# Unread products of the identity on TensorE at the beginnings of three stages

## The edit

Before the turns in the first and third stage, between them and behind the first gate product, and at three places at the beginning of attention, TensorE multiplies the identity (read as bfloat16) with itself, 512 columns wide, into a bank that nobody reads then. The identity's load moves from SyncE's queue, where it was second behind the first block of tokens, to the head of ScalarE's. One wait is new: in attention TensorE waits for the high parts of the first queries ahead of the last group of such products.

```diff
+    def warm(self, pe, bank, count):
+        tile = self["ident"].bitcast(BF16)
+        for _ in range(count):
+            pe.matmul(bank[:].rearrange("p (a k) -> p a k", a=2), tile[:, 0:P],
+                      tile.unsqueeze(1).broadcast_to([P, 2, 2 * P]), start=True, stop=True)
...
+WARM_FIRST, WARM_BETWEEN, WARM_BLOCK = 14, 5, 3
...
     def sync(sp):
         sp.dma_start(X[0][:], x_v[:, rows(0), :]).then_inc(x_loaded[0], 16)
-        con.load_ident(sp)
...
+        con.load_ident(act)
         nm.root(act, 0)
...
         pe.wait_ge(con.ident_loaded, 16)
+        con.warm(pe, p.BANKS[7], WARM_FIRST)
         turn(0)
+        con.warm(pe, p.BANKS[7], WARM_BETWEEN)
         turn(1)
+        con.warm(pe, p.BANKS[7], WARM_BETWEEN)
         pe.wait_ge(gate_split, 4)
...
             logits(b)
+            if b < 1:
+                con.warm(pe, p.BANKS[7], WARM_BLOCK)
             if b + 2 < NB:
                 turn(b + 2)
...
+            con.warm(pe, OB, 2 * WARM_FIRST)
             for c in range(DC):
                 x_turn(0, c)
+            con.warm(pe, OB, WARM_FIRST // 2)
             pe.wait_ge(sem["w_lo"], 2)
             for g in range(DC):
                 project(0, 0, g, S[g])
...
             for c in range(DC):
                 x_turn(1, c)
+            pe.wait_ge(sem["q_hi"], DC)
+            con.warm(pe, S[1], WARM_FIRST)
             for i in range(2):
                 scores(0, 0, 0, 0, i)
```

More of the change, by code:

```diff
@@ L56, in __init__, with load_ident @@
             self[n] = self.tiles[n][:]
[L57 to L61, removed]
+        self.asked = self.ident_asked = False
+    def load_ident(self, act):
+        if not self.ident_asked:
+            act.dma_start(self.tiles["ident"][:], self.sources["ident"]).then_inc(self.ident_loaded, 16)
+        self.ident_asked = True
+    def warm(self, pe, bank, count):
[3 more added lines that the diff above has]
+                      tile.unsqueeze(1).broadcast_to([P, 2, 2 * P]), start=True, stop=True)
     def load_rest(self, sp):
```

## What the kernel has to compute

```python
def ffn(h):                                   # h: (tokens, 256)
    scores = softmax(h @ gate_w.T).T
    weight, idx = top_k(scores, 512)
    xg = h[idx]
    y = (gelu(xg @ Wg) * (xg @ Wu)) @ Wd      # one set of weights an expert
    out = zeros_like(h).at[idx].add(y * weight)
    return out + (gelu(h @ Sg.T) * (h @ Su.T)) @ Sd.T
def attn(h):                                  # q, k, v projections with biases, chunks of 128
    intra = softmax(q @ k.T * scale) @ v      # within a chunk
    inter = softmax(causal(q @ k_means.T * scale)) @ v_means
    return (intra + inter) @ wo.T + bo
x = x + 0.5 * ffn(layernorm(x))
x = x + attn(layernorm(x))
x = x + 0.5 * ffn(layernorm(x))
```

## The kernel as it stood

| what | before |
|---|---|
| time, median of 3 runs | 2046.24 us (2042.23 to 2049.35) |
| time of the profiled execution | 2046.31 us |
| its span in the profile | 2044.5 us |
| TensorE products busy | 1890.4 us (92%), 12,348 products |
| VectorE busy | 1471.1 us (72%) |
| ScalarE busy | 775.8 us (38%) |
| mean granted clock of TensorE | 0.977 |
| TensorE's idle time ahead of its first product in the first, second and third stage | 11.05, 23.71 and 13.97 us |

### One profiled run, no edit

How to read it: one execution, slowest core, us unless ns; L and a number is a source line. 1 busy time by engine, 2 the same in 40 slices (tenths; PEclk the granted TensorE clock), 3 DMA queues, 4 the chain that set the end, 5 groups by cost and what they waited for, 6 DMA issues and landing times. The chain is left out here.

```text
span 2044.5 us, 35624 instructions
## 1 busy us (share of the span) xinstructions
PE 1890.4 (92%) x12348; PEld 1667.7 (82%) x12348; DVE 1471.1 (72%) x2996; ACT 775.8 (38%) x1356; POOL 456.2 (22%) x353
## 2 busy tenths in 40 slices
PE   5999999999999994799999995999999999999996
PEld 4888888888888884699899984787888888888885
DVE  6675877778777773777777656676687777877773
ACT  6333333333333331344444434533333333333331
POOL 0001232333323333011111110001133232332322
PEclk9999999999999997899999997999999999999998
DMA  7423454444544433734444405513444454444541
GB/s 232 109 39 66 110 127 113 116 118 108 128 109 116 120 85 75 184 108 131 142 138 118 116 28 176 160 25 70 102 106 128 106 121 120 107 126 105 123 110 21
DMA packets 154285, 227.07 MB, mean 111 GB/s; under 512 B 23876, under 2 KB 102212, under 8 KB 153924
## 3 DMA queue, kind: packets, MB, share of 16 engines
q1 hardware_dynamic: 120724, 182.50, 30.7%
q0 software_dynamic: 33024, 43.01, 12.7%
q10 hardware_dynamic: 432, 0.20, 0.1%
HBM read 170.07 MB, written 63.44 MB: 114 GB/s over the span
## 5 line engine op out<-in xcount | busy, mean ns | idle before, releaser
L117 PE MATMUL f_bank<-f_xth,f_w_part 128*128 128x512 f32 x2560 | 865.8, 397 | 0.0
L117 PEld LDWEIGHTS f_bank<-f_w_part,f_h_part 128*128 128x128 f32 x3840 | 500.4, 189 | 74.6 <-DVE f_h_part L376 38.9
L117 PEld LDWEIGHTS f_bank<-f_xth,f_w_part 128*128 128x128 f32 x2560 | 481.4, 188 | 97.2
L117 PE MATMUL f_bank<-f_w_part,f_h_part 128*128 128x256 f32 x3840 | 518.6, 285 | 31.1 <-DVE f_h_part L376 28.1
L117 PE MATMUL f_bank<-f_xtl,f_w_part 128*128 128x512 f32 x1280 | 503.6, 393 | 0.0
L353 ACT ACTIVATE f_x_or_hidden<-f_bank 128x512 f32<-128x512 f32 x320 | 192.1, 600 | 671.7 <-PE f_bank L117 671.6
L360 DVE TENSOR_TENSOR f_x_or_hidden<-f_x_or_hidden,f_bank 128x512 f32<-128x512 f32 x320 | 218.9, 684 | 260.6 <-ACT f_x_or_hidden L353 152.6
L117 PEld LDWEIGHTS f_bank<-f_xtl,f_w_part 128*128 128x128 f32 x1280 | 240.7, 188 | 37.8
L923 DVE TENSOR_TENSOR f_w_part<-f_w_raw,f_w_part 128x768 fp32r<-128x768 f32 x248 | 235.8, 952 | 18.1 <-ACT f_w_part L881 18.0
L376 DVE TENSOR_TENSOR f_h_part<-f_x_or_hidden,f_h_part 128x512 fp32r<-128x512 f32 x320 | 221.5, 692 | 29.8 <-ACT f_h_part L369 12.6
L881 ACT ACTIVATE f_w_part<-f_w_raw 128x768 fp32r<-128x768 f32 x248 | 209.2, 844 | 0.0
(11 more groups left out here) (200 smaller groups left out, 1849.3 us busy)
## 6 DMA issues: line engine op xcount, KB each, us to landing
f_w_raw<-in_expert_w SPq DMA_DIRECT2D x248, 384.0 KB, 3.1
at_k_stack<-k_rows SPq DMA_DIRECT2D x189, 64.0 KB, 2.4
at_q_stack<-q_rows SPq DMA_DIRECT2D x21, 512.0 KB, 7.4
table<-f_xn_or_y SPq DMA_DIRECT2D x16, 512.0 KB, 5.0
q_rows<-at_q_part SPq DMA_DIRECT2D x32, 256.0 KB, 2.6
k_rows<-at_k_part SPq DMA_DIRECT2D x32, 256.0 KB, 8.7
f_x_or_hidden<-in_x SPq DMA_DIRECT2D x8, 512.0 KB, 6.9
x_after_ffn<-f_xn_or_y POOLq DMA_DIRECT2D x8, 512.0 KB, 6.1
```

What stands on the lines that cost most here:

```text
L117: ins = pe.matmul(out, lhs[a], rhs[b], start=first and n == 0, stop=last and n == 2, skip_group_check=True)
```

## Timing with the edit

The edit hardly moved the run time (-0.32%).

| what | before | after |
|---|---|---|
| time, median | 2044.34 us (8 runs) | 2038.41 us (2035.60 to 2040.51, 8 runs) |
| ratio, 95% interval | | 0.9968 (0.9956 to 0.9980) |
| time of the profiled execution | 2046.31 us | 2037.02 us |
| its span | 2044.5 us | 2035.2 us |
| TensorE products | 12,348 | 12,451 |

The medians differ by 5.9 us; the interval lies on both sides of 0.3%. The two profiled executions differ by 9.3 us, so they overstate the change by 3.4 us. This is the first line of the busy times on the page of after (busy us, share of the span, number of instructions): 103 more products, and TensorE 19.5 us busier for it.

A forecast was written before the change was run, and what follows sets the result against it. The prediction took ScalarE and VectorE to bound the mixtures of experts, and a chain through TensorE to bound attention's beginning. Its terms, 0.5 + 2.6 + 0.5 = 3.6 us less, gave 2042.5 us, range 2036 to 2048 us.

The forecast's parts named there:

- the likeliest case: Whole kernel: the summed gains give 3.6 us less, about 2042.5 us, inside the spread of the runs before.
- A change of less than 0.3%: Whole kernel: the time stays within 0.3% of before, chance 0.66.
- the half microseconds for faster fills in the two mixtures of experts: First and third stage: 0.5 us allowed for each, since a faster TensorE mostly waits longer for ScalarE and VectorE.
- Attention: turn and split products become fast, the first scores come 2.6 us earlier, and the loop of chunks with them: Attention's beginning: the turn gains 0.9 us, twelve split products 1.7 us, so scores and chunk loop come 2.6 us earlier.
- First stage: 0.5 us, from the faster TensorE: First mixture of experts: only 0.5 us, since ScalarE is busy 4.94 of 5 us and the second turn waits for it.
- Third stage: 0.5 us, since VectorE and ScalarE set its pace: Second mixture of experts: only 0.5 us, with ScalarE busy 9.75 and VectorE 9.83 of 10 us.
- It ends slower if the added products hold up the turns: All fills: added products running late or slowly push fills back some 4 us, about 2050 us; chance of slower 0.08.
- A faster fill also brings the clock up for the chunks behind it, and the time reaches 2037 us: Chunks behind the fills: a faster fill raises their clock too, reaching 2037 us; chance of faster 0.26.

## Afterwards

### Why the prediction came out right in its sum, and where a term failed

The forecast was 3.6 us less, 2042.5 us, in a range of 2036 to 2048 us. Measured were 2038.41 us and 5.9 us less, so way and range held, with a gain larger than the likeliest case. A change of less than 0.3% was given the largest chance; the ratio of 0.9968 (0.9956 to 0.9980) lies just beyond that, with an interval on both sides of it.

The main cause of the measured outcome is two parts of like size, each shown by a kernel with that part alone. Moving the load of the identity, 64 KB, off SyncE's queue gave 2042.51 us against 2045.38 us (ratio 0.9987, 0.9978 to 0.9997), and the products at attention's beginning gave 2042.83 us against 2045.38 us (0.9988, 0.9977 to 0.9999). Both together, without any products in the mixtures of experts, gave 2039.94 us against 2045.26 us. The products in the two mixtures of experts alone changed nothing (ratio 1.0005, 0.9994 to 1.0016).

That the time fell inside the range is in part luck: about half of the gain came from a part that the forecast gave no price, and two of its three terms, the half microseconds for faster fills in the two mixtures of experts, did not show in the fills.

- *Attention: turn and split products become fast, the first scores come 2.6 us earlier, and the loop of chunks with them.* The mechanism held. The size agrees to the decimal (2.6 us by the medians with these products alone), and that is luck: by the clocks of the executions the median mixes some that gained more with some that gained little or nothing. In the changed kernel's profile the twelve split products fell from 4.85 to 3.04 us (forecast 3.1) and the turn from 1.97 to 1.09 us (forecast 1.04). There the first scores came 3.5 us earlier after the first turn and chunk 0 4.4 us, more than forecast; the six-product projection behind the first scores ran in 1.55 and not 2.76 us. That is what an execution gives in which the clock holds. With the products in attention alone, four of ten executions had a mean clock no higher than before, and in the one of these that was profiled the split products took 4.54 us and the stretch up to chunk 0 was no shorter (45.8 us). That the new wait or the mere presence of instructions does not do it was shown with the same number of products at 16 columns: split products 4.45 us, time 2045.86 us against 2045.38 us.
- *First stage: 0.5 us, from the faster TensorE.* This is the term that failed. The prediction gave the identity's move to the other queue no price, and read this stage's pace from a window (30 to 35 us) in which TensorE itself was busy all of the 5 us. The first stage had a wait that stands in ScalarE's timeline: for its third normalise, which writes the buffer of the first block again, ScalarE sat idle for 5.93 us until that block's store to DRAM had landed. With the load moved and no products at all, the normalise behind that store started at 20.61 instead of 22.07 us, and the shared expert's first product at 48.31 instead of 50.70 us; over four kernels with the load moved and four without, that product starts 2.3 us apart by the means. The added products brought nothing there that could be seen: with them and the load as before it started at 50.48 us; with the load moved it was 47.52 and 48.68 us with products, 47.78 and 48.31 us without.
- *Third stage: 0.5 us, since VectorE and ScalarE set its pace.* The reason was right and the half microsecond was none: with 34 products ahead of the turn TensorE was at full clock through the whole fill, and it still took 33.7 us, within the 33.6 to 34.9 us of all other traces. In the change as made, 14 products ended 5.54 us too early, and the turn was slow (1.97 us) anyway.
- *It ends slower if the added products hold up the turns.* Ahead of the first turns they did not: attention's 28 products ended 0.86 us before the turn's data, the first stage's 14 ended 2.88 us before. Behind the first gate product the three added ones ran slowly (1.50 us) and put off the third turn by some 0.6 us, to 22.86 us, where its data was ready at 22.26 us; the gate products behind it still waited 1.69 us for VectorE.
- *A faster fill also brings the clock up for the chunks behind it, and the time reaches 2037 us.* The time came near that figure by another way: the mean clock over the loop of chunks was 0.99 before and 0.98 after.

So 0.5 + 2.6 + 0.5 came out as about 2.9 (the queue) + 2.6 (attention) + 0 by the kernels with one part each. What stays open: the whole change stands at 0.9968 and the two parts without the products in the mixtures of experts at 0.9981 (0.9969 to 0.9994). With the load moved and attention's products in both, five executions with products in the mixtures of experts too (34 and not 14 ahead of the third stage's first turn) took 2036.37 to 2037.85 us, and twelve without took 2038.76 to 2047.23 us beside them. So these products do seem to take off a further part, 2.7 us by these medians, which they did not do alone; by what way is not shown, as the fills that they stand in were no shorter.

The Trainium skill, "DMA: Bandwidth & Descriptors", section "Issuing engines are not separate DMA queues", says that spreading DMAs over engines saves only the time on the sequencer to start them, usually small beside the DMA. The traces agree: the identity's issue took 0.49 us, beside 3.8 us from the issue to its landing, and with the load moved the weights' load went out at 9.46 instead of 10.45 us. In front of a store that ScalarE waited for, this small time went with 2.9 us of the kernel, by the medians.

### What to carry to other kernels

Price every line of a diff, the side line too: one load of 64 KB moved off a crowded queue was worth about as much as the products in attention alone, and more than those in the mixtures of experts alone. Keeping TensorE at work shortened a fill here only where its own products are on the chain up to the next stage (attention's projections); where ScalarE and VectorE set the pace the fill was no shorter, even with the clock at full all through. And such products have to last until the work comes: 14 that ended 5.54 us ahead of the third stage's first turn left it slow, 34 that ended 0.92 us ahead made it fast. Even then a clock that was won can be lost again before it is used, as in one of four traces with attention's products.

### What the runs showed of the hardware that was not expected

The clock's hold differs from one execution to the next, and what decides it is not shown. The changed kernel and the one with 34 products in the third stage are the same program up to 1236 us, yet the gate's products of the second block in the first stage ran fast in one and slow in the other, behind idle times of 1.69 and 2.67 us (granted clock 1.00 and 0.51 from 25 to 30 us):

```profile
26.08 0.50 PE L125 MATMUL f_bank<-f_xth,f_p_gate_part 128*128 128x512 f32 x1 [1.69 <-DVE f_xtl L460]
```

```profile
25.97 0.79 PE L125 MATMUL f_bank<-f_xth,f_p_gate_part 128*128 128x512 f32 x1 [2.67 <-DVE f_xtl L460]
```

In attention an idle time of 1.35 us left the clock at full in three traces, and behind one of 2.02 us it was lost in another. The length of the gap alone does not tell: the second turn of the changed kernel's first stage ran fast (1.09 us) behind 2.01 us, and with the load moved and the products in attention alone the first scores ran fast (0.73 us) behind 2.46 us. The Trainium skill, "TensorE: Matmul & The Clock Gate", section "Part 1: The HAM clock gate", says that the default is the throttled state, that activity releases it, and that the point of the change differs from run to run because the chip's watch over activity runs freely; the traces agree on the first two (granted clock 0.50 while TensorE stood idle ahead of attention, 1.00 behind the 28 products) and show a difference between executions, with 3.04 us and 4.54 us for the same twelve products behind the same 28 and 7 added products. Of the eight executions of the changed kernel none had a mean clock under 0.980, and of the twelve without the products in the mixtures of experts five took over 2042 us, which no execution of the changed kernel did; whether the one has to do with the other was not tried.
